# Four layers on one core: the experts' first product turned round, and idle products on TensorE at stages' beginnings

### What does this kernel compute?

```python
def _L0_ffn_ref(x, w_fc, w_proj, w_gate):
    H, NE, K = 768, 8, 2
    router_probs = jax.nn.softmax(jnp.einsum('btc,ce->bte', x, w_gate), axis=-1)
    top_p, top_i = jax.lax.top_k(router_probs, K)
    top_p = top_p / jnp.sum(top_p, axis=-1, keepdims=True)
    h_all = jnp.einsum('btc,che->bthe', x, w_fc.reshape(C, H, NE))
    h = jnp.take_along_axis(h_all, top_i[:, :, None, :], axis=-1)
    h = jax.nn.gelu(h, approximate=True)
    o_all = jnp.einsum('bthk,hce->btcke', h, w_proj.reshape(H, C, NE))
    o = jnp.take_along_axis(o_all, top_i[:, :, None, :, None], axis=-1)[..., 0]
    return jnp.einsum('btck,btk->btc', o, top_p)
...
def _L1_ffn_ref(x, Wg, W1, b1, W2, b2):
    scores = jax.nn.softmax(jnp.mean(x, axis=1) @ Wg.T, axis=-1)
    _, idx = jax.lax.top_k(scores, 1)
    sel = idx[:, 0]
    h = jax.nn.gelu(jnp.einsum('bth,ehf->betf', x, W1) + b1[None, :, None, :], approximate=False)
    y = jnp.einsum('betf,efh->beth', h, W2) + b2[None, :, None, :]
    w = scores * jax.nn.one_hot(sel, E, dtype=scores.dtype)
    return jnp.einsum('beth,be->bth', y, w)
...
h = _L0_tok_ref(x, ...)
h = h + _L0_attn_ref(_layernorm(h, axis=-1), ...)
h = h + _L0_ffn_ref(_layernorm(h, axis=-1), ...)
h = h + _L1_attn_ref(_layernorm(h, axis=-1), ...)
h = h + _L1_ffn_ref(_layernorm(h, axis=-1), ...)
```

### What does the change do?

Both expert stages compute their first product the other way round: the expert's weights are the stationary operand and the turned rows the moving one, so that hidden columns come out on partitions, as the second product needs them. The hidden rows are no longer turned. Operands are plain fp32, without high and low parts. Of the 192 rows of the weights, 128 are contracted in six products of full height; the other 64 are stored twice over, three blocks of columns on partitions 0 to 63 and three on 64 to 127, and contracted in six products of half height that alternate between the two. VectorE copies the tile's expert's weights to a double buffer ahead of the product. The second stage's bias is added by the activation, which is split into six. The down weights of the first experts are loaded during the state-space stage. The residual gather of the second stage has semaphores of its own. `stay_busy` issues products whose results nobody reads, at the beginning of the frame merging, behind the last projection, in both dispatches, before the first tiles of both expert stages, and in the first four turns of the linear attention.

```diff
+def stay_busy(nc, to, of, count):
+    for _ in range(count):
+        nc.tensor.matmul(to, of, of, start=True, stop=True)
...
-            w = ExpertMemory(nc, late)
             with ExitStack() as first:
-                w.hold_first(nc, first)
                 room = first.enter_context(nc.sbuf_tensor("hidden_room_1", [P, 4 * HID], F32))
-                routed = pair_dispatch(nc, m, banks, w, first, room)
-                run = experts(nc, m, ps, 1, E1, T1, first, room, m.expert1, m.token1, routed, dram["x1"], dram["y1"], [m.w_fc_high, m.w_fc_low], w.w_proj, None,
-                              ACT.Gelu_apprx_tanh, (w.w_proj_loaded, 16), split=w, dram=dram)
+                routed = pair_dispatch(nc, m, banks, first, room)
+                run = experts(nc, m, ps, 1, E1, T1, first, room, m.expert1, m.token1, routed, dram["x1"], dram["y1"], m.w_fc, w.w_proj, None,
+                              ACT.Gelu_apprx_tanh, ((m.w_fc_loaded, 16 * STACK_LOADS), (w.w_proj_loaded, 16 * E1)), load_next=lambda sp, t: w.load_next(sp, t, dram))
...
 def load_stacked(sp, to, rows, n_exp, loaded):
 
-    to = to.rearrange("p (e c h) -> p e c h", e=n_exp, c=2)
+    to = to.rearrange("p (e h) -> p e h", e=n_exp)[:, :, 0:UP]
     rows = rows.rearrange("p (e c h) -> p e c h", e=n_exp, c=2)
-    over = P - HD
-    sp.dma_start(to[0:HD, :, 0, :], rows[:, :, 0, :]).then_inc(loaded, 16)
-    sp.dma_start(to[HD:P, :, 0, :], rows[0:over, :, 1, :]).then_inc(loaded, 16)
-    for top in (0, LEFT):
-        sp.dma_start(to[top:top + LEFT, :, 1, :], rows[over:HD, :, 1, :]).then_inc(loaded, 16)
+    over, half = P - HD, HID // 2
+    sp.dma_start(to[0:HD, :, 0:HID], rows[:, :, 0, :]).then_inc(loaded, 16)
+    sp.dma_start(to[HD:P, :, 0:HID], rows[0:over, :, 1, :]).then_inc(loaded, 16)
+    for n in range(2):
+        sp.dma_start(to[n * LEFT:(n + 1) * LEFT, :, HID:], rows[over:HD, :, 1, n * half:(n + 1) * half]).then_inc(loaded, 16)
...
+    def load_next(self, sp, t, dram):
+        if t.i in LOAD_AT:
+            e = LOAD_AT.index(t.i)
+            of_one = slice(e * 2 * HID, (e + 1) * 2 * HID)
+            at = e * (UP + HC)
+            load_stacked(sp, self.w1[:, at:at + UP + HC], dram["w1"][0:HD, of_one], 1, self.w1_loaded)
+            sp.dma_start(self.w1[:, at + UP:at + UP + HC], dram["w1"][HD:HD + 1, e * 2 * HID:e * 2 * HID + HID].rearrange("a (c p) -> p (a c)", p=P),
+                         allow_slow_non_contiguous=True).then_inc(self.w1_loaded, 16)
...
+                pe.wait_ge(square_set, 1)
+                stay_busy(nc, ps_none, square[:, :], 9)
...
+                    if t.i == 0:
+                        stay_busy(nc, ps_none, square[:, :], 6)
...
+                    if t.i < 3:
+                        stay_busy(nc, ps_none, square[:, :], (4, 4, 2)[t.i])
...
+                pe.wait_ge(taps, 3 * (5 * (N_TOK // SB - 1) + 1))
+                stay_busy(nc, banks[0][:, 0:P], m.c["ident"], 28)
...
+                def load_next(t):
+                    if t.i < E1:
+                        of_one = slice(t.i * HC * D, (t.i + 1) * HC * D)
+                        sp.dma_start(weights.w_proj[:, of_one], dram["w_proj"][:, of_one]).then_inc(weights.w_proj_loaded, 16)
+                pipelined(sp, TILES, [(8, store), (0, copy_tile), (2, load_next)], 12, straight=True)
                 for sent in row_sent:
...
-                def high_weights(t):
-                    e = t.i - 6
-                    if 0 <= e < E1_EARLY:
-                        of_one = slice(e * 2 * HID, (e + 1) * 2 * HID)
-                        act.activation(m.w_fc_high[:, of_one], m.w_fc[:, of_one], ACT.Identity).then_inc(m.w_fc_high_ready, 1)
-                act.wait_ge(m.w_fc_loaded, 16 * STACK_LOADS)
-                pipelined(act, TILES, [(2, decays), (5, squares), (9, take_turned), (3, skips), (3, high_weights)], 12, straight=True)
+                pipelined(act, TILES, [(2, decays), (5, squares), (9, take_turned), (3, skips)], 12)
...
-        for e in range(E1_EARLY, E1):
-            act.activation(w.of_expert(m.w_fc_high, e), w.of_expert(m.w_fc, e), ACT.Identity).then_inc(m.w_fc_high_ready, 1)
...
+        stay_busy(nc, banks[4][:, 0:P], m.c["ident"], 4)
...
-def experts(nc, m, ps, tag, n_exp, n_tiles, ctx, room, tile_expert, tile_token, routed, src, dst, w_up, w_down, b_down, gelu, down_loaded, merge=None, split=None, dram=None):
-    HIGH, LOW = 0, 1
-    FIRST, STACK, REST, ONES = 0, 1, 2, 3
+def experts(nc, m, ps, tag, n_exp, n_tiles, ctx, room, tile_expert, tile_token, routed, src, dst, w_up, w_down, b_down, gelu, loaded, merge=None, load_next=None):
     biased = b_down is not None
-    terms = [(REST, HIGH, 0, P), (FIRST, LOW, 0, P), (ONES, LOW, 1, LEFT + 2) if biased else (STACK, LOW, 1, P), (FIRST, HIGH, 0, P), (STACK, HIGH, 1, P)]
-    pieces = [(512, HID - 512), (0, 512)]
+    width = UP + HC if biased else UP
+    HALF = HC // 2
...
-    xt = sb("rows_turned", [P, 2, 4, P], F32R)
-    hid = room[:, 0:2 * HID].rearrange("p (o n) -> p o n", o=2)
-    ht = room[:, 2 * HID:4 * HID].rearrange("p (o c n) -> p o c n", o=2, c=HC)
+    xt = sb("rows_turned", [P, 2, 2, P])
+    hid = room[:, 0:2 * HID].rearrange("p (o c n) -> p o c n", o=2, c=HC)
...
+    w_now = sb("expert_weights", [P, 2, width])
...
+    ps_x = [ps[:, b, 0:2 * P].rearrange("p (c t) -> p c t", c=2) for b in (0, 3)]
+    ps_h = [[ps[:, b, 0:HALF * P].rearrange("p (c t) -> p c t", c=HALF) for b in pair] for pair in ((1, 2), (6, 7))]
+    ps_y = [ps[:, b, 0:D] for b in (4, 5)]
...
-        if biased:
-            pe.wait_ge(ones_set, 2)
+        stay_busy(nc, ps[:, 7, 0:P], c["ident"], 7 if merge else 12)
         pe.wait_ge(routed.experts_set, 1)
 
         def turn_rows(t):
             pe.wait_ge(x_twice, t.i + 1)
-            need(pe, x_out, x_outs * t.i)
-            need(pe, x_low, 2 * t.i)
-            nc.tensor.transpose(ps_x[:, 0, :], x[:, t.odd, 0:P], c["ident"])
-            nc.tensor.transpose(ps_x[:, 1, :], x[:, t.odd, P:2 * P], c["ident"]).then_inc(x_mm, 1)
+            need(pe, x_out, t.i - 1)
+            nc.tensor.transpose(ps_x[t.odd][:, 0, :], x[:, t.odd, 0:P], c["ident"])
+            nc.tensor.transpose(ps_x[t.odd][:, 1, :], x[:, t.odd, P:2 * P], c["ident"]).then_inc(x_mm, 1)
 
         taken = {}
 
@@ -1418,117 +1410,96 @@
         take_experts(0)
 
         def up(t):
-            if split and isinstance(t.i, int) and t.i == 0:
-                pe.wait_ge(split.low_ready, n_exp)
-            e = taken[t.i]
-            pe.wait_ge(x_out, x_outs * (t.i + 1))
-            pe.wait_ge(x_low, 2 * (t.i + 1))
-            need(pe, act_done, t.i - 1)
-            for at, width in pieces:
-                for x_part, w_part, block_of, k in terms:
-                    last = nc.tensor.matmul(ps_h[t.odd][:, at:at + width], xt[0:k, t.odd, x_part, :],
-                                            w_up[w_part][0:k, bass.ds((e * 2 + block_of) * HID + at, width)],
-                                            start=(x_part, w_part) == terms[0][:2], stop=(x_part, w_part) == terms[-1][:2])
-            last.then_inc(up_mm, 1)
-        def turn_hidden(t):
-            pe.wait_ge(act_done, t.i + 1)
-            need(pe, t_out, 2 * t.i)
+            if t.i == 0:
+                stay_busy(nc, ps[:, 7, 0:P], c["ident"], 3)
+            pe.wait_ge(w_set, t.i + 1)
+            pe.wait_ge(x_out, t.i + 1)
+            need(pe, act_done, HC * (t.i - 1))
             for ch in range(HC):
-                last = nc.tensor.transpose(ps_t[ch // 4][:, (ch % 4) * P:(ch % 4 + 1) * P], hid[:, t.odd, ch * P:(ch + 1) * P], c["ident"])
-                if ch in (3, 5):
-                    last.then_inc(t_mm, 1)
+                nc.tensor.matmul(ps_h[t.odd][ch // HALF][:, ch % HALF, :], w_now[:, t.odd, ch * P:(ch + 1) * P], xt[:, t.odd, 0, :], start=ch % HALF == 0, stop=False)
+            for ch in range(HALF):
+                for half in range(2):
+                    at = slice(half * LEFT, half * LEFT + LEFT)
+                    done = nc.tensor.matmul(ps_h[t.odd][half][:, ch, :], w_now[at, t.odd, HID + ch * P:HID + (ch + 1) * P], xt[at, t.odd, 1, :], start=False, stop=ch == HALF - 1)
+                    if ch == HALF - 1:
+                        done.then_inc(up_mm[half], 1)
 
         def down(t):
-            if isinstance(t.i, int) and t.i == 0:
-                pe.wait_ge(*down_loaded)
+            if t.i == 0:
+                pe.wait_ge(*loaded[1])
             e = taken.pop(t.i)
-            pe.wait_ge(t_out, 2 * (t.i + 1))
-            need(pe, y_out, t.i)
+            need(pe, y_out, t.i - 1)
             for ch in range(HC):
                 if ch == 2 and t.i + 2 < n_tiles and t.i + 2 not in taken:
                     take_experts(t.i + 2)
-                last = nc.tensor.matmul(ps_y, ht[:, t.odd, ch, :], w_down[:, bass.ds((e * HC + ch) * D, D)], start=ch == 0, stop=ch == HC - 1)
+                if biased or ch % HALF == 0:
```

(120 more changed lines are left out.)

93 lines of the change are left out of this document (28 added, 65 removed).

### Where does the old version spend its time?

One profiled execution on the slowest core, in us unless ns is written; L12 is line 12 of the kernel. 1 busy time (PEld: TensorE's weight loads), 2 busy tenths in 40 slices (PEclk: granted clock), 3 DMA queues, 4 the chain that ended last, 5 costly groups with the idle time before them and its releaser, 6 DMA issues. The chain is left out here.

```text
span 628.8 us, 11806 instructions
## 1 busy us (share of the span) xinstructions
PE 520.4 (83%) x3467; PEld 452.6 (72%) x3467; DVE 359.6 (57%) x1116; ACT 242.8 (39%) x579; POOL 222.8 (35%) x332
## 2 busy tenths in 40 slices
PE   4999879959989612999999999997687842999995
PEld 3667768847877502899999999995576741889994
DVE  2466538887999796444545454442456643445543
ACT  1368756664675250222222222222535541222230
POOL 1144500004977420212121221203777313466541
PEclk9999859988999755999999999997579985899998
DMA  9992000005232260131131311111335321122210
GB/s 263 244 205 50 2 0 2 0 2 145 83 104 71 73 276 7 39 95 39 53 87 47 92 45 45 40 37 40 88 88 158 99 78 33 49 65 63 64 52 19
DMA packets 39766, 47.84 MB, mean 76 GB/s; under 512 B 5633, under 2 KB 33618, under 8 KB 39586
## 3 DMA queue, kind: packets, MB, share of 16 engines
q1 hardware_dynamic: 32754, 33.48, 19.1%
q0 software_dynamic: 6000, 12.30, 7.2%
q10 hardware_dynamic: 960, 1.38, 0.8%
HBM read 31.56 MB, written 10.32 MB: 67 GB/s over the span
## 5 line engine op out<-in xcount | busy, mean ns | idle before, releaser
L1469 ACT ACTIVATE hidden_room<-psum 128x768 f32<-128x768 f32 x57 | 46.2, 811 | 206.6 <-PE psum L1429 193.7
L1380 POOL DMA_INDIRECT rows_in<-x,token x57 | 56.2, 986 | 176.3 <-PE psum L1407 155.3
L1513 DVE TENSOR_TENSOR rows_turned<-psum,rows_turned 128x128 fp32r<-128x128 f32 x57 | 16.6, 292 | 122.4 <-ACT rows_turned L1462 93.8
L1451 PE MATMUL psum<-w_proj,hidden_room 128*128 x468 | 82.6, 326 | 1.1 <-DVE hidden_room L1504 1.1
L1451 PEld LDWEIGHTS psum<-w_proj,hidden_room 128*128 128x128 f32 x468 | 75.1, 190 | 1.4 <-issue 1.3
L1429 PE MATMUL psum<-w_fc_high,rows_turned 128*128 x234 | 64.1, 356 | 8.1 <-DVE w_fc_low L1476 8.0
L1504 DVE COPY hidden_room<-psum 128x512 f32<-128x512 f32 x114 | 58.4, 552 | 3.5 <-PE psum L1438 0.9
L1438 PE MATMUL psum<-const,hidden_room 128*128 128x128 f32 x342 | 47.7, 276 | 0.9 <-ACT hidden_room L1469 0.9
L705 PE MATMUL psum<-w_fc_high 97*128 (+3 forms) x192 | 47.9, 413 | 0.6 <-PEq L401 0.6
L1429 PEld LDWEIGHTS psum<-w_fc_high,rows_turned 128*128 128x128 f32 x234 | 39.3, 192 | 12.3 <-issue 8.7
L788 DVE SCALAR_TENSOR_TENSOR conv_out<-psum,param,conv_out 128x496 f32<-128x496 f32 (+2 forms) x60 | 41.6, 715 | 8.0 <-ACT conv_out L727 6.6
(11 more groups left out here) (279 smaller groups left out, 1112.1 us busy)
## 6 DMA issues: line engine op xcount, KB each, us to landing
xbc_tile<-xbc SPq DMA_DIRECT2D x16, 320.0 KB, 2.8
w_proj<-in_w_proj SPq DMA_DIRECT2D x1, 4608.0 KB, 14.5
y<-rows_out SPq DMA_DIRECT2D x39, 96.0 KB, 1.6
sz<-in_x SPq DMA_DIRECT2D x16, 192.0 KB, 7.3
w_fc_low<-in_w_fc SPq DMA_DIRECT2D x2, 1536.0 KB, 30.8
w_fc_low<-in_w_fc SPq DMA_DIRECT2D x1, 2304.0 KB, 17.6
w<-in_w SPq DMA_DIRECT2D x3, 576.0 KB
x<-xf_tile SPq DMA_DIRECT2D x16, 96.0 KB, 1.6
```

The lines of the kernel that those rows point to most:

```text
L1380: nc.gpsimd.indirect_dma_start(out=x[:, t.odd, 0:D], out_offset=None, in_=src, in_offset=bass.IndirectOffsetOnAxis(ap=tile_token[:, t.i:t. ...
L1451: last = nc.tensor.matmul(ps_y, ht[:, t.odd, ch, :], w_down[:, bass.ds((e * HC + ch) * D, D)], start=ch == 0, stop=ch == HC - 1)
L1469: act.activation(hid[:, t.odd, :], ps_h[t.odd], gelu).then_inc(act_done, 1)
L1513: nc.vector.tensor_tensor(xt[:, t.odd, REST, :], ps_x[:, 0, :], xt[:, t.odd, FIRST, :], ALU.subtract).then_inc(x_low, 1)
```

### What were the times without the change?

| | before |
|---|---|
| time, median of 3 runs | 624.76 us (622.01 to 624.86) |
| profiled execution, own time | 630.95 us |
| its span | 628.8 us |
| TensorE matmul busy | 520.4 us (83%) |
| TensorE weight load busy | 452.6 us (72%) |
| VectorE busy | 359.6 us (57%) |
| ScalarE busy | 242.8 us (39%) |
| GpSimd busy | 222.8 us (35%) |
| mean granted clock of TensorE | 0.899 |

### Faster or slower?

The kernel now needs 4.2% less time.

| | before | after |
|---|---|---|
| time, median | 624.81 us (622.01 to 625.58, 4 runs) | 598.12 us (597.21 to 600.29, 4 runs) |
| profiled execution, own time | 630.95 us | 597.21 us |
| its span | 628.8 us | 595.1 us |
| TensorE matmul busy | 520.4 us (83%) | 531.8 us (89%) |
| TensorE weight load busy | 452.6 us (72%) | 472.0 us (79%) |

The ratio is 0.9583, 95% interval 0.9549 to 0.9617: 26.7 us faster by the medians.

The account below looks back on a forecast made before the run. The prediction took TensorE to bound both expert stages and summed 624.8 - 12.5 (tiles) - 11 (first experts' wait) - 2 (second experts' rows) - 8 (clock, conversions) - 3 (drain) + 2 (loads, copies) = 590 us, range 570 to 610.

Parts of the forecast that it names:

- The conversions ahead of the first experts: First experts' beginning: without eight VectorE subtractions of 1.69 us, down weights loaded earlier, the first product starts near 237, 11 us sooner.
- The gain of the tile: Both expert stages: a row tile takes 4.37 us instead of 4.59, 0.22 less, over 57 tiles 12.5 us.
- The overlap of half-height passes: New first product: twelve half-height passes in alternating row groups overlap only partly, 0.9 us; fully side by side 0.65.
- the half-height passes ran one after another: Case in the expert tiles: if only the overlap fails, a tile is 4.77 us and the time about 613 us.
- The clock elsewhere and the second weights' conversions: Idle products at 440 to 450 us, 120 to 150 and behind both experts' beginnings, plus lost second-weight conversions, return 8 us.
- The second experts' earlier rows: Second expert stage's beginning: the first rows no longer wait for the residual's gather, 2 us saved.
- The shorter drain: Each expert stage has one pipeline step less to drain, 3 us saved.
- The cost of 2 us for the weights' earlier load and VectorE's copies: The earlier weight load and VectorE's copies of expert weights add 2 us.
- The rival of 643 us: Expert tiles: VectorE's copies hold up GpSimd's gathers, half-height passes run singly; tile 5.3 us, about 643 us; slower given 0.04.

### Why was the prediction right in the total and wrong in its steps?

The time was forecast at 590 us, range 570 to 610, and is 598.1 us. The direction and the range held; two terms were wrong in opposite directions, and a third came out near its number by a wrong reason.

**The main cause of the 26.7 us is work and waits at stages' beginnings, not the product itself.** The kernel before, with idle products added in the frame merging and the subtractions for the first experts' low weights cut down, its expert products otherwise untouched, ran at 0.9672 of its time (0.9589 to 0.9754), 20.5 us less. Between the traces, 11.1 us come from the stretch between the first dispatch and the experts' first product, 9.0 us from the frame merging.

**The conversions ahead of the first experts: the wait was right.** Forecast: without eight subtractions of 1.69 us on VectorE the first product comes 11 us earlier. The stretch went from 32.2 to 21.1 us, 11.1 less. With only these subtractions cut in the old kernel it went to 20.8. The time of that kernel, though, was only 2.7 us under before's (0.9957, 0.9903 to 1.0011): in its trace the frame merging, which the cut does not touch, took 94.3 us instead of 86.3.

**The gain of the tile: wrong, 12.5 us forecast, none measured in the first expert stage.** The forecast took 0.66 us of transposes off each of 57 tiles and reckoned the new first product at 1.30 us for twelve full-height and 0.9 us for twelve half-height passes. A tile of the first stage takes 4.57 us in both kernels. The step that failed is that a change between passes of full and of half height was put at nothing. Single passes show it: a full-height pass starts 0.11 us after the last (0.112, where 0.108 was forecast), and so does a pair of half-height ones, but at each change of height two gaps are longer by 0.10 us each, 0.39 us per tile for the two changes. They lie around the half-height passes and in the second product, which takes 2.05 us instead of 1.95. At each expert stage's end two second products follow each other with nothing between, and the second of them, with no half-height pass ahead of it, takes 1.95 us again (24 passes in 4.17 us, 12 in 2.22):

```profile
401.48 4.17 PE L1438 MATMUL psum<-w_proj,hidden_room 128*128 x24
```

Over 57 tiles 0.39 us are 22 us, an estimate of what the changes of height cost. Without them a tile would take 4.18 us. That the change of height is the cause is read from where the gaps stand, in nearly every tile of the changed kernel and in the one with all half-height passes on the same partitions; no run varied the number of changes. In the second expert stage the tiles of before took 4.72 us in the mean and most of after's 4.57; more than that gave went in one tile of 8.42 us, whose cause is open.

The Trainium skill, page TensorE: Matmul & The Clock Gate, section LDWEIGHTS (loading the stationary operand), puts a load at its columns / 1.2 ns, 107 ns for 128, whatever the rows. The trace agrees on the rows (mean 189 ns for a load of 64 rows, 193 ns for one of 128, each overlapping the next), and the passes, with one load each, start 111 ns apart.

**The overlap of half-height passes: the 0.9 us were luck, the overlap was needed.** The forecast took the overlap to be partial, from a row of the frame merging in which twelve passes were busy 0.88 us. Twelve half-height passes took 0.87 us, but for another reason: the pairs overlap fully, six pairs 0.112 us apart are 0.67 us, what the forecast gave for passes fully side by side, and 0.20 us are the gaps of the change of height. The row that it went by, of before, has the same two parts, a first pair followed by 0.16 us and then pairs 0.11 us apart (four passes in 0.39 us):

```profile
44.51 0.33 PE L428 MATMUL psum<-w_qk,sz 128*64 128x128 f32 x2
...
44.67 0.39 PE L428 MATMUL psum<-w_qk,sz 128*64 128x128 f32 x4
```

So too much for the pairs, 0.23 us, hid part of the 0.39 left out, and 0.04 was missing for full-height passes: 4.37 - 0.23 + 0.39 + 0.04 = 4.57. The forecast also said that if the half-height passes ran one after another the time would be about 613 us. With all of them on partitions 0 to 63 twelve took 1.53 us, a tile 5.23 us, and the kernel 637.4 us in one execution, some 6 us of it in the state space, which that edit does not touch. 57 tiles of 0.66 us more are 37.6 us, over the 26.7 that the change gained: by this estimate it would have made the kernel slower without the alternation.

The Trainium skill, page TensorEngine Tiling (Array Packing), section Key Properties, says that different tiles can load weights and multiply in parallel; the trace agrees: the passes of a pair start together, and twelve took 0.87 us against 1.53 on the same partitions.

**The frame merging: left out of the sum, 9.0 us between the traces.** The forecast counted idle products only where the granted clock read below 1, and so gave this stage nothing. The groups of twelve passes told more: 1.55 us each until about 34 us and 0.88 us from there. When the rate doubles there is a matter of the execution: about 34 us in the trace of before, between 51 and 55 us in that of the kernel with the subtractions cut, not at all in one execution of the changed kernel without idle products, whose merging took 113.5 us. In four traces with the idle products it ends between 77.3 and 78.8 us. With these alone in the old kernel the ratio was 0.9878 (0.9768 to 0.9988), 7.6 us. How much of the 26.7 us by the medians is the merging's stays open: the other stages differ by 24.7 us between the traces and leave 2.0, the two kernels with idle products there give 7.6 and about 9. A part of the 9.0 is what the traced execution of before lost over its median.

The Trainium skill, page TensorE: Matmul & The Clock Gate, section Seeing it yourself, warns that clock events in a trace have been seen to be unreliable. The trace agrees: its row reads 1.00 from 10 to 20 us, where a group took 1.55 us instead of 0.88.

**The clock elsewhere and the second weights' conversions: 8 us forecast, not measured apart.** The linear attention, without conversions and without idle products, took 82.3 us, where four traces of the old kernel, with the conversions, took 84.9 to 87.0: 2.6 to 4.7 us. With the idle products it took 81.1. Outside the merging, the changed kernel without any idle product had a span of 523.6 us against 517.8 with them, but 3.9 of these 5.8 us lie in the state space, which took 76.9 us in the one and, with idle products ahead of it, 73.0 and 79.1 in two traces. So for the idle products outside the merging nothing is shown.

**The small terms.** The second experts' earlier rows: 2 us forecast, 1.1 between the traces, but the old kernel took 12.1 us there in three other executions, less than after's 12.5, so nothing is shown for it. The shorter drain: 3 us forecast; the first expert stage became 4.7 us shorter at equal tiles, so at its beginning and end (2.0 us of it without idle products), and the second 2.4, with its tile of 8.42 us in it. The cost of 2 us for the weights' earlier load and VectorE's copies: the state space was 1.1 us shorter, the stretch before it 1.0 us longer, and no wait above 0.5 us for the copies shows.

The terms that missed, up to 12.5 us too much and 9.0 too little, hid each other in part. Between the traces the gain was 33.7 us against 34.8 forecast; 7.0 of the 8.1 us by which the time missed are the difference of 33.7 and 26.7, before's traced execution against its median for the most part. The rival of 643 us, gathers held up by VectorE's copies, did not come about: a tile of the first stage stayed at 4.57 us with a copy of 0.91 us (mean of 39) in each of the first stage.

### What carries over to other kernels?

Count the changes between full-height and half-height passes in TensorE's program: here two per tile took 0.39 us, all that the new product would have saved, and several tiles' half-height passes in one go, which was not tried, would have fewer. Do not divide a group's busy time by its count: 1.50 us for twelve passes holds the last one's tail, and 0.87 us from start to start held a change of height; compare single passes. A conversion of operands costs most where it stands alone at a stage's beginning: its removal gave 11 us there while the shorter product gave nothing. Before trusting a clock column, divide the duration of one group of like instructions early in the trace by that of a late one.

### What did the runs show of the hardware?

- Before, TensorE was busy 8.98 of 10 us and still at half rate; the moment of the rise varied from execution to execution, from about 34 us to not within 104 us. Behind idle products (18 passes from 1.05 us on and 12 from 5.50 in the trace of after) the first real group, which starts between 7.2 and 8.2 us, was at the full rate in all four traces with them.
- Half-height fp32 passes of 128 columns that alternate between partitions 0 to 63 and 64 to 127 start in pairs, 0.11 us from pair to pair (four in 0.39 us); on the same partitions twelve take 1.53 us instead of 0.87. Full-height passes are 0.11 us apart.
- Around each change between full and half height two gaps between passes were some 0.10 us longer (0.21 instead of 0.11, 0.26 instead of 0.16), 0.39 us per tile.
- Two executions can differ by 8 us in a stage whose code is the same (94.3 against 86.3 us); a stage table told what an interval of the whole, 0.9903 to 1.0011, could not.
